# Order of the graph convolutions on TensorE: projections together, then the fp32 products of three graphs

## The diff under test

The convolution step of TensorE makes left, right and own projections first, then mixing of graph c, the transpose of the attention matrix of c + 1, the transposes of h of c + 3, and the gram product of c + 2. The split `hT` has three buffers (`PARTS`), the low parts lie in `odd_low`, and the attention transpose lies in `headsT_bank` instead of `u_bank` (in `u_bank` for the first graph, in `gT_bank` for the last). The other engines' steps are reordered to suit. In the last convolution all three chunks of the next keys come after the mixing.

```diff
+PARTS = 3
-        gT_high, gT_low = two_graphs(odd_high[:, 0:2 * FEATURES]), two_graphs(odd_high[:, 2 * FEATURES:4 * FEATURES])
+        gT_high, gT_low = graphs(odd_high, PARTS), graphs(odd_low, PARTS)
-        u_at, attnT_at = u_bank[:, 0:NODES], u_bank[:, NODES:2 * NODES]
+        u_at = u_bank[:, 0:NODES]
+        def attnT_at(c):
+            return ((u_bank if c == 0 else gT_bank if c == CONVS - 1 else headsT_bank))[:, 128:256]
...
             def transpose_attn(c):
                 pe.wait_ge(e_adj_done, c + 1)
-                pe.transpose(attnT_at, e_adj[:], ident).then_inc(attnT_made, 1)
+                if c > 1:
+                    pe.wait_ge(attnT_kept, c)
+                if c == CONVS - 1:
+                    pe.wait_ge(gT_rounded, CONVS)
+                pe.transpose(attnT_at(c), e_adj[:], ident).then_inc(attnT_made, 1)
...
             def gram(c):
                 pe.wait_ge(gT_kept, c + 1)
                 if c > 0:
-                    pe.wait_ge(attnT_kept, c)
+                    pe.wait_ge(e_adj_done, c)
+                if c == 1:
+                    pe.wait_ge(attnT_kept, 1)
...
             def convolution_step(c):      # TensorE
                 last, last_but_one = c + 1 == CONVS, c + 2 == CONVS
-                if c > 0:
-                    project_left(c)
-                transpose_attn(c)
                 if c == 0:
                     project_own(c)
+                    gram(1)
+                    transpose_g(2)
                     project_out(GRAPHS - 1)
-                if last:
-                    project_k(2, 0)
-                elif c > 0:
-                    transpose_g(c + 1)
-                if last_but_one:
-                    transpose_h(2, 0)
-                    transpose_h(2, 1)
-                if c > 0:
+                else:
+                    project_left(c)
+                    if last_but_one:
+                        transpose_h(2, 0)
+                        transpose_h(2, 1)
                     project_right(c)
-                if not last:
-                    gram(c + 1)
-                if c > 0:
                     project_own(c)
                 mix(c)
-                if last:
-                    project_k(2, 1)
-                    project_k(2, 2)
+                if not last:
+                    transpose_attn(c + 1)
+                if c + 3 < CONVS:
+                    transpose_g(c + 3)
+                if c + 2 < CONVS:
+                    gram(c + 2)
                 if last_but_one:
                     transpose_h(2, 2)
                     for m in range(CHUNKS):
                         project_q(2, m)
+                if last:
+                    for m in range(CHUNKS):
+                        project_k(2, m)
...
             def convolution_step(u, c):   # ScalarE, after the change
                 if c > 0:
                     square_out(c - 1)
+                else:
+                    keep_gT(1)
+                if c + 2 < CONVS:
+                    keep_gT(c + 2)
+                if c == 0:
                     normalise_of_step(u - 1)
+                if not last:
+                    conv_exponentials(c + 1)
+                if c > 0:
+                    normalise_of_step(u - 1)
                 relu_out(c - 1)
...
             def convolution_step(u, c):   # VectorE, after the change
                 if c > 0:
                     mix_own(c - 1)
                     find_out_mean(c - 1)
+                    split_attn(c)
+                if not last and c > 0:
+                    conv_max(c + 1)
+                if c > 0:
+                    centre(c - 1)
+                    scale(c - 1)
...
                 keep_side(c, left, left_bank, BL, left_made, left_kept)
+                if c == 0:
+                    split_attn(0)
+                    keep_side(c, right, right_bank, BR, right_made, right_kept)
+                    conv_max(1)
+                if not last:
+                    weigh_with_adj(c + 1)
+                if c > 0:
+                    keep_convolved(c - 1)
+                if not last:
+                    find_denominator(c + 1)
+                    square_denominator(c + 1)
...
+                if c > 0:
+                    keep_side(c, right, right_bank, BR, right_made, right_kept)
+                if r is not None:
+                    moments_of(r, r % GRAPHS)
+                if c > 0:
+                    keep_own(c)
```

More of the change, by code:

```diff
@@ L88, in build @@
                    odd_high[:, :].rearrange("p (c b n) -> p c b n", c=CHUNKS, b=GROUP))
-        hT_low = (sb("hT_low", [128, CHUNKS, GROUP, NODES], F32R), sb("odd_low", [128, CHUNKS, GROUP, NODES], F32R))
+        odd_low = sb("odd_low", [128, CHUNKS * GROUP * NODES], F32R)
+        hT_low = (sb("hT_low", [128, CHUNKS, GROUP, NODES], F32R),
+                  odd_low[:, :].rearrange("p (c b n) -> p c b n", c=CHUNKS, b=GROUP))
         qT = sb("qT", [128, 2, CHUNKS, GROUP, NODES])
@@ L101, in build, with graphs @@
         headsT_low = sb("headsT_low", [128, 2, CHUNKS, NODES], F32R)
-        def two_graphs(ap):
-            return ap.rearrange("p (g c n) -> p g c n", g=2, c=CHUNKS)
-        gT_high, gT_low = two_graphs(odd_high[:, 0:2 * FEATURES]), two_graphs(odd_high[:, 2 * FEATURES:4 * FEATURES])
+        def graphs(ap, count):
+            return ap[:, 0:count * FEATURES].rearrange("p (g c n) -> p g c n", g=count, c=CHUNKS)
+        gT_high, gT_low = graphs(odd_high, PARTS), graphs(odd_low, PARTS)
         odd_queries = qT[:, 1].rearrange("p c b n -> p (c b n)")
-        gT = two_graphs(odd_queries[:, 0:2 * FEATURES])
+        gT = graphs(odd_queries, 2)
         left, right = (odd_queries[:, k * FEATURES:(k + 1) * FEATURES] for k in (2, 3))
@@ L387, in transpose_h @@
                     pe.wait_ge((headsT_kept, y_kept)[c], GRAPHS)
+                    pe.wait_ge(attnT_kept, CONVS - 1)
                 elif n == 3 and c < 2:
@@ L566, in project @@
                 for k in range(CHUNKS):
-                    mm = product(to[:, 0:FEATURES], gT_high[:, c % 2, k], gT_low[:, c % 2, k],
+                    mm = product(to[:, 0:FEATURES], gT_high[:, c % PARTS, k], gT_low[:, c % PARTS, k],
                                  weights_high[:, slot(i), k], weights_low[:, slot(i), k], k)
@@ L682, in _ @@
             transpose_g(1)
+            transpose_attn(0)
             wait_probsT(GRAPHS - 1, CHUNKS - 2)
@@ L763, in start_attention @@
                     square_x(FIRST_LATE)
+                    keep_k(2, 2)
                     normalise_of_step(FIRST_LATE)
@@ L818, in keep_gT @@
                 act.wait_ge(gT_made, c + 1)
+                if c > 1:
+                    act.wait_ge(gT_split, c - 1)
                 act.copy(flat(gT[:, c % 2]), gT_bank[:, 0:FEATURES]).then_inc(gT_kept, 1)
-                act.copy(flat(gT_high[:, c % 2]), gT_bank[:, 0:FEATURES]).then_inc(gT_rounded, 1)
+                act.copy(flat(gT_high[:, c % PARTS]), gT_bank[:, 0:FEATURES]).then_inc(gT_rounded, 1)
             def conv_exponentials(c):
@@ L849, in convolution_step @@
             def convolution_step(u, c):
+                last = c + 1 == CONVS
                 if c > 0:
                     square_out(c - 1)
[L852 to L856, removed]
+                else:
[3 more added lines that the diff above has]
+                if c == 0:
                     normalise_of_step(u - 1)
-                if c + 1 == CONVS:
-                    keep_k(2, 0)
+                if not last:
+                    conv_exponentials(c + 1)
+                if c > 0:
+                    normalise_of_step(u - 1)
                 relu_out(c - 1)
-                if c + 1 < CONVS:
-                    conv_exponentials(c + 1)
+                if c + 2 == CONVS:
+                    round_hT(2, 0)
+                    round_hT(2, 1)
+                square_x(u)
+                if not last and u in SPLIT_IN_STEP:
+                    round_weight(SPLIT_IN_STEP[u])
                 if c + 2 == CONVS:
@@ L866, in convolution_step @@
                         keep_q(2, m)
[L867 to L872, removed]
+                if last:
+                    normalise_of_step(u)
                     square_out(c)
+                    keep_k(2, 0)
                     keep_k(2, 1)
-                    normalise_of_step(u)
-                    keep_k(2, 2)
             act.dma_start(consts[:], consts_in).then_inc(consts_loaded, 16)
@@ L974, in split_gT @@
                 pool.wait_ge(gT_rounded, c + 1)
-                pool.tensor_tensor(flat(gT_low[:, c % 2]), flat(gT[:, c % 2]), flat(gT_high[:, c % 2]).bitcast(F32),
+                pool.tensor_tensor(flat(gT_low[:, c % PARTS]), flat(gT[:, c % 2]), flat(gT_high[:, c % PARTS]).bitcast(F32),
                                    ALU.subtract).then_inc(gT_split, 1)
@@ L987, in convolution_step @@
                     out_deviation(c - 1)
-                if c + 1 < CONVS:
-                    split_gT(c + 1)
+                else:
```

(19 more changed lines are left out.)

## What the kernel has to compute

```python
u = einsum('bld,bmd->blm', h, h) / sqrt(384)          # "gram"
p = softmax(u); delta = p * adjacency
attn = delta / (sum(delta, axis=2) + 1e-10)
h_left, h_self, h_right = h @ W_left.T + b_left, h @ W_self.T + b_self, h @ W_right.T + b_right
ctx = where(j > i, attn, 0) @ h_left + diag(attn)[..., None] * h_self + where(j < i, attn, 0) @ h_right
o = relu((ctx - mean(ctx)) / sqrt(var(ctx) + 1e-12) * gamma + beta)
```

## Where the time went without the edit

| | before |
|---|---|
| time, median of 3 runs | 369.83 us (369.63 to 370.08) |
| profiled execution, its own time | 369.66 us |
| its span, slowest core | 367.5 us (all cores 365.8 to 367.5) |
| TensorE busy, matmul | 346.0 us (94%) |
| VectorE busy | 268.8 us (73%) |
| ScalarE busy | 218.0 us (59%) |
| GpSimd busy | 175.6 us (48%) |
| granted TensorE clock, slowest core | 0.995 |

### Its profile

How to read it: one execution, slowest core, us unless ns; L and a number is a source line. 1 busy time by engine, 2 the same in 40 slices (tenths; PEclk the granted TensorE clock), 3 DMA queues, 4 the chain that set the end, 5 groups by cost and what they waited for, 6 DMA issues and landing times.

```text
span 367.5 us, 7659 instructions; the slowest of 8 cores (365.8 to 367.5 us)
## 1 busy us (share of the span) xinstructions
PE 346.0 (94%) x2524; PEld 299.7 (82%) x2524; DVE 268.8 (73%) x1074; ACT 218.0 (59%) x722; POOL 175.6 (48%) x250
## 2 busy tenths in 40 slices
PE   4998899998999999999999999999999997999986
PEld 3887687877687999898889989998988776888864
DVE  3748766889868887777667666778763496769994
ACT  2556786997544354545654533555544389959871
POOL 2150557786732556644555532476622207526562
PEclk9999899999999999999999999999999999999999
DMA  7842036220100049140026021005002000000101
GB/s 185 241 125 66 2 66 108 66 67 13 55 2 0 1 70 84 21 129 0 2 36 138 0 79 52 1 3 107 2 0 66 0 3 1 2 24 23 45 22 64
DMA packets 13078, 18.11 MB, mean 49 GB/s; under 512 B 880, under 2 KB 13040, under 8 KB 13040
## 3 DMA queue, kind: packets, MB, share of 16 engines
q1 hardware_dynamic: 12896, 17.44, 21.1%
q10 hardware_dynamic: 144, 0.20, 0.2%
HBM read 16.06 MB, written 1.57 MB: 48 GB/s over the span
## 4 chain that ended last, share of the span: by engine, by line
PE 74%; ACT 10%; DVE 9%; issue 3%; DMA 2%; POOL 1%; POOLq 0%; SPq 0%; DVEq 0%
PE bank L338 17%; PE bank L340 16%; PE bank L339 16%; ACT probs L732 6%; PE bank L594 5%; PE bank L609 4%; PE bank L607 4%; PE bank L472 4%; DVE probs L1089 3%; PE bank L486 2%; PE bank L585 2%; PE bank L451 2%; DVE row_abs L1099 2%; DMA x<-x_in 2%; ACT probsT L741 1%
## 5 line engine op out<-in xcount | busy, mean ns | idle before, releaser
L338 PE MATMUL bank<-weights_high,odd_high 128*128 128x384 f32 x240 | 91.0, 379 | 0.0
L339 PE MATMUL bank<-weights_low,odd_high 128*128 128x384 f32 x240 | 80.4, 335 | 0.0
L732 ACT ACTIVATE probs<-probs,neg_row_max 128x128 f32<-128x128 f32 x192 | 74.7, 399 | 6.0 <-DVE row_abs L1099 6.0
L956 POOL TENSOR_TENSOR probs<-probs,inv_kept 128x512 f32<-128x512 f32 x44 | 45.6, 1063 | 62.7 <-DVE inv_kept L1107 62.6
L340 PE MATMUL bank<-weights_high,odd_high 128*128 128x384 f32 x216 | 72.6, 336 | 0.0
L338 PEld LDWEIGHTS bank<-weights_high,odd_high 128*128 128x128 f32 x240 | 45.3, 189 | 3.2 <-issue 0.2
L339 PEld LDWEIGHTS bank<-weights_low,odd_high 128*128 128x128 f32 x240 | 45.3, 189 | 3.0
L1089 DVE CUSTOM_DVE_ANT_0 probs<-adj,bank 128x128 f32<-128x128 f32 x192 | 43.3, 281 | 3.5 <-PE bank L451 3.5
L340 PEld LDWEIGHTS bank<-weights_high,odd_high 128*128 128x128 f32 x216 | 40.5, 188 | 0.0
L1218 DVE TENSOR_TENSOR qT<-bank,vectors 128x384 f32<-128x384 f32 x48 | 26.6, 554 | 18.1 <-PE bank L340 18.0
L832 ACT ACTIVATE probsT<-bank,o_sum 128x384 f32<-128x384 f32 x24 | 14.0, 582 | 40.4 <-DVE bank L1266 40.4
(11 more groups left out here) (109 smaller groups left out, 832.9 us busy)
## 6 DMA issues: line engine op xcount, KB each, us to landing
weights<-weight SPq DMA_DIRECT2D x17, 576.0 KB, 5.0
vectors<-vector SPq DMA_DIRECT2D x19, 192.0 KB, 8.5
x<-x_in SPq DMA_DIRECT2D x8, 192.0 KB, 7.1
y_out<-x SPq DMA_DIRECT2D x8, 192.0 KB, 1.9
adj<-adj_in SPq DMA_DIRECT2D x2, 256.0 KB, 9.7
consts<-consts_in ACTq DMA_DIRECT2D x1, 192.0 KB, 3.1
```

The costliest lines, as they stand in the source:

```text
L338: pe.matmul(to, left_high, right_high, start=c == 0, stop=False)
L339: pe.matmul(to, left_high, right_low, start=False, stop=False)
L732: ins = act.activation(probs[:, a % 2, h], probs[:, a % 2, h], ACT.Exp, scale=-1.0, bias=neg_row_max[:, a % 2, h:h + 1], accum_out=row_sum ...
L956: pool.tensor_tensor(probs[:, a % 2, at], probs[:, a % 2, at], inv_kept[:, a % 2, at].unsqueeze(2).to_broadcast([128, PER_CHUNK, NODES]), ...
```

## Forecast, written ahead of the run

The prediction took TensorE to bound the kernel in the convolutions. Its terms, 2.2 + 0.8 + 0.5 = 3.5 us saved, gave 366.3 us, within 364.8 to 368.9 us, with chance 0.82 of faster.

## On the chip

The edit hardly moved the run time (-0.48%).

| | before | after |
|---|---|---|
| time, median | 369.83 us | 368.06 us |
| profiled span, slowest core | 367.5 us | 365.9 us |
| TensorE busy | 346.0 us | 344.6 us |
| VectorE busy | 268.8 us | 275.7 us |
| ScalarE busy | 218.0 us | 213.8 us |

The ratio is 0.9952, with a 95% interval of 0.994 to 0.9963: faster by 1.77 us, half of the 3.5 us that were forecast. A ratio under an experiment is against the kernel before, run beside it.

What follows compares the result with a forecast made beforehand.

Steps and rivals of the forecast that it cites:

- TensorE bounds the convolutions, and only what lies between its groups can be won: In the convolutions TensorE is busy 58.00 of 58.00 us, VectorE 43.02; none of TensorE's arithmetic is removed.
- About 0.10 us in each of 22 steps from the wait of the gram product, 2.2 us: Gram product no longer waits for `attnT_kept`: 1.12 us there against 1.02 undisturbed, in some 22 steps, 2.2 us.
- 0.8 us from the same wait in the second convolution: Second convolution: the wait that left TensorE idle 0.83 us goes too, counted as 0.8 us.
- 0.5 us from fewer changes of number format: Mixing, transposes and gram product in one fp32 run: one format change per graph, not three; 0.5 us by estimate.
- The sum of 3.5 us: Whole kernel: 2.2 + 0.8 + 0.5 = 3.5 us gained, so 366.3 us.
- The strongest way to the other side: `right_kept` 0.3 us late, TensorE waits before each of 23 mixings: 7 us more, 373 us; slower had chance 0.09.
- The last mixing ahead of the key products helps little: Last convolution: the mixing comes ahead of all three key products, said to help the tail little; no size given.

## Review

### Why the prediction had the sign and the mechanism, and twice the size

The kernel went from 369.83 to 368.06 us, ratio 0.9952 (0.994 to 0.9963). The main cause of the gain is that the transpose of the attention matrix no longer shares a bank with the attention matrix, so that the gram product of the next graph doesn't wait until VectorE has read the transpose. With only that done to the kernel before (for all graphs but the first and the last but one), its order of work untouched, the time was 367.07 us, ratio 0.9917 (0.989 to 0.9943), and a steady step 7.12 us in place of 7.21. The changed kernel has 7.11. The new order brings 0.013 us a step, and at its start it gives back 1.5 us.

- *TensorE bounds the convolutions, and only what lies between its groups can be won.* Right. It was busy 57.00 of 57.00 us after as well.
- *About 0.10 us in each of 22 steps from the wait of the gram product, 2.2 us.* Right in the sum, from fewer steps and a little more in each: before the change the place around the gram product, from the start of the last product ahead to that of the second one behind, took 1.11 to 1.19 us in 20 steps, and the last gram product was undisturbed at 1.02 us already. The trace has 0.108 us a step between the fourth and the 22nd mixing; with the two steps ahead and the two behind, about 2.2 us. Of it 0.094 us a step came with the banks alone.
- *0.8 us from the same wait in the second convolution, read from its idle time.* A little small: that step fell by 1.07 us, from 8.18 to 7.11.
- *0.5 us from fewer changes of number format.* Nearly nothing was there. Moving three fp32 transposes between two fp32r projections, with two more changes in each step, left a steady step at 7.11 us. At most the 0.013 us a step by which the old order with the banks changed (7.12 us) stays behind the new one can be put to the grouping, 0.3 us in 22 steps.
- *The sum of 3.5 us.* This step failed: it had gains alone. They came to 2.2 + 1.07 = 3.3 us, and the new order had two costs in the first four convolutions that the sum left out.
  - The gram product of graph 1 now stands ahead of the last attention projection, while the transpose of graph 0 still shares its bank. TensorE waited 0.66 us there, and the stretch grew by 0.84 us beyond the work moved into it. With that transpose in another bank the stretch fell by 0.91 us and the time from 368.06 to 366.94 us. The diff showed this wait, `if c == 1: pe.wait_ge(attnT_kept, 1)`; I priced the waits that were taken away and not the one that was kept and moved forward.
  - The second half of a mixing waited for VectorE's right half twice, 0.63 us in all. VectorE idled 2.11 us in front of the weighing of graph 1 and kept the own rows of graph 0 and the output of the last attention behind it, and in the first steps it has layer-norm moments to make as well. With these two kept in that idle time the 0.63 us went and the time fell further, from 366.94 to 366.13 us.
  - 3.3 - 0.84 - 0.63 = 1.8 us, and 1.77 were measured.
- *The strongest way to the other side: the right half comes late in all 23 mixings, 373 us.* The mechanism was real, its reach was not: it hit the second and third mixing, where VectorE carried a backlog, and no steady one.
- *The last mixing ahead of the key products helps little.* Right. The last steps and what follows them up to the first scores gained 0.42 us, of which 0.33 us is work that moved to the front.

The weight loads fit a wait that TensorE hardly shows as idle and that costs 0.1 us. In the kernel before, the first weight load of the gram product came only with the product itself, which starts 0.20 us after the product ahead of it at 173.36 where 0.17 us is usual (weight loads, then the product, on TensorE's two timelines):

```profile
173.53 0.74 PEld L594 LDWEIGHTS bank<-qT 128*128 128x128 f32 x6 [0.15 <-issue]
```

```profile
173.56 0.91 PE L594 MATMUL bank<-qT 128*128 128x128 f32 x6
```

The last gram product of the same kernel, where the wait was long over, has its first weight load 0.17 us ahead:

```profile
267.93 0.81 PEld L594 LDWEIGHTS bank<-qT 128*128 128x128 f32 x6
```

```profile
268.10 0.83 PE L594 MATMUL bank<-qT 128*128 128x128 f32 x6
```

So it is in a steady step without the wait, in the old order with the banks alone changed: it ran under the product ahead of it (started at 169.32, the gram product at 169.49):

```profile
169.32 0.81 PEld L604 LDWEIGHTS bank<-qT 128*128 128x128 f32 x6
```

The Trainium skill, "TensorE: Matmul & The Clock Gate", section "Step-by-step: what each phase is for", says that TensorE pulls weight loads ahead of products in flight, so that the next tile's weights load while this one runs. The trace agrees: 0.17 us ahead where nothing is waited for, 0.03 us where the wait ends late.

The kernel with three transposes moved between two projections took 368.82 us and lost 1.1 us in the second convolution. That this was a wait for the normalised h is only argued: the trace names ScalarE's normalisation in front of their weight load, for 1.2 us (it ends at 117.80 us, and they start at 117.86), and no run took it away.

### What to carry to other kernels

When two results share a PSUM bank and one has a reader on another engine, look whether a free bank can take one of them before reordering anything: here that alone gave 2.8 us, and the reordering with it 1.8. Price a reordering at its ends as well as in its steady step, with every wait that stays on its new place, and look at what the helping engines have still to do when the first steps begin. When the bounding engine shows as fully busy on both sides, measure distances between like instructions in its timeline and subtract the work that changed place.

### What the runs showed of the hardware that was not expected

- A change between fp32 and fp32r products costs TensorE next to nothing if nothing is waited for: around three transposes put between projections, from the last product ahead (167.50) to the second one behind (168.18), 0.68 us pass, of which the transposes take 0.33 and two products 0.35.
- A wait that ends a little late costs more than the delay of the product behind it. That product starts 0.20 us after the one ahead (173.36 to 173.56) in place of 0.17 (169.32 to 169.49), but up to the second product behind the group it takes 1.12 us (173.36 to 174.48) against 1.01 (169.32 to 170.33). What goes with it is the weight load, which starts 0.03 us ahead in place of 0.17.
- A bank changed for one use can put the same wait on another: with one transpose placed in the bank that the next stage's transposes write, TensorE stood idle 1.39 us there, and the time was 1.4 us longer (368.43 us against 367.07).
